# One load for two batches of records in the message passes of a graph network kernel

### Which function is being tuned?

```python
def spline_basis(pseudo):
    pos = pseudo * (KS - 1)
    i0 = jnp.clip(jnp.floor(pos), 0, KS - 2).astype(jnp.int32)
    frac = pos - i0
    combos = jnp.asarray(_COMBOS)
    basis = jnp.prod(jnp.where(combos[None] == 1, frac[:, None, :], 1.0 - frac[:, None, :]), axis=-1)
    idx = jnp.sum((i0[:, None, :] + combos[None]) * jnp.asarray(_STRIDES)[None, None, :], axis=-1)
    return (basis, idx)

def spline_conv(x, row, col, basis, idx, W, b):
    N = x.shape[0]
    Fout = W.shape[2]
    z = jnp.einsum('ni,kio->nko', x, W).reshape(N * K, Fout)
    gathered = z[col[:, None] * K + idx]
    msg = jnp.einsum('es,eso->eo', basis, gathered)
    out = jax.ops.segment_sum(msg, row, num_segments=N)
    deg = jax.ops.segment_sum(jnp.ones_like(msg[:, 0]), row, num_segments=N)
    return out / jnp.maximum(deg, 1.0)[:, None] + b
...
h = jax.nn.elu(spline_conv(h, row, col, basis, idx, stn2_w, stn2_b))   # 64 features
...
return spline_conv(x, row, col, basis2, idx2, conv_w, conv_b)          # 32 features
```

### What does the change do?

SyncE issues one load for two batches, of twice the size, into two neighbouring slots of the same four-slot ring: 112 loads in place of 224 in each pass. A load now waits until both slots are free, that is for the fold and the row numbers of the later one of the two batches that held them. There is one semaphore for a pair of slots in place of one for each slot. Nothing is changed in what VectorE, ScalarE, TensorE and GpSimd do, but for the semaphore that VectorE and ScalarE wait for.

```diff
-                loaded = [sem_in(c, f"loaded{n}") for n in range(R)]
+                loaded = [sem_in(c, f"loaded{q}") for q in range(R // 2)]
...
                     def _(sp):
-                        def load(k, t, n):
-                            sp.wait_ge(s_fold, k + 1)
-                            sp.wait_ge(s_idx, k + 1)
-                            sp.dma_start(cin[:, n, :, :].rearrange("p g w -> p (g w)"), view[:, ds(t * W, G * W)]).then_inc(loaded[n], 16)
                         with sp.Fori(0, NIC) as i:
-                            for n in range(R):
-                                load(i * R + n, i * STEP + n * G, n)
+                            for q in range(R // 2):
+                                k = i * R + 2 * q
+                                sp.wait_ge(s_fold, k + 2)
+                                sp.wait_ge(s_idx, k + 2)
+                                sp.dma_start(cin[:, 2 * q:2 * q + 2, :, :].rearrange("p n g w -> p (n g w)"),
+                                             view[:, ds(k * (G * W), 2 * G * W)]).then_inc(loaded[q], 16)
...
-                            v.wait_ge(loaded[n], 16 * (i + 1))
+                            v.wait_ge(loaded[n // 2], 16 * (i + 1))
...
-                                act.wait_ge(loaded[n], 16 * (i + 1))
+                                act.wait_ge(loaded[n // 2], 16 * (i + 1))
```

### Where does the old version spend its time?

One profiled execution on the slowest core, in us unless ns is written; L12 is line 12 of the kernel. 1 busy time (PEld: TensorE's weight loads), 2 busy tenths in 40 slices (PEclk: granted clock), 3 DMA queues, 4 the chain that ended last, 5 costly groups with the idle time before them and its releaser, 6 DMA issues. The chain is left out here.

```text
span 12477.5 us, 178799 instructions
## 1 busy us (share of the span) xinstructions
PE 6224.3 (50%) x43919; PEld 4958.7 (40%) x43932; DVE 5470.8 (44%) x10147; ACT 2311.9 (19%) x6702; POOL 6816.0 (55%) x6936
## 2 busy tenths in 40 slices
PE   5200266656777666644033536655554555643524
PEld 1100055546767444443022425534444444432423
DVE  9200365555555788856033423461112333543425
ACT  0000044433333111100021132201111111122030
POOL 0777367765777777726034170027777777444070
PEclk8555677775555788855555555575555555555555
DMA  9920022213333111149944342200000111134344
GB/s 354 167 32 5 21 74 83 83 64 104 104 102 105 45 53 53 49 55 166 142 104 116 86 155 46 41 12 14 14 14 17 28 28 28 35 108 119 82 153 80
DMA packets 1426903, 979.04 MB, mean 78 GB/s; under 512 B 1005919, under 2 KB 1279363, under 8 KB 1409099
## 3 DMA queue, kind: packets, MB, share of 16 engines
q1 hardware_dynamic: 915018, 523.31, 19.1%
q0 software_dynamic: 246144, 270.92, 7.0%
q10 hardware_dynamic: 265600, 183.22, 6.7%
HBM read 455.13 MB, written 560.15 MB: 81 GB/s over the span
## 5 line engine op out<-in xcount | busy, mean ns | idle before, releaser
L2506 POOL DMA_INDIRECT msg<-msg,idx x1792 | 1746.6, 975 | 591.9 <-issue 540.6
L2336 POOL DMA_INDIRECT cell<-rec,idx x944 | 929.3, 984 | 1106.5 <-ACT rec L2324 824.8
L984 POOL DMA_INDIRECT run_h<-rec,idx x816 | 799.8, 980 | 1224.8 <-ACT rec L968 1038.1
L665 DVE TENSOR_TENSOR oh<-iota_f,rd 128x512 bf16<-128x512 f32 (+1 forms) x1185 | 823.6, 696 | 1381.8 <-PE ps L2259 1008.0
L2059 POOL DMA_INDIRECT cell<-rec,idx x936 | 973.0, 1039 | 398.8 <-issue 283.9
L1736 POOL DMA_INDIRECT rec_d<-rec,idx x880 | 908.5, 1032 | 453.5 <-issue 266.2
L396 POOL DMA_INDIRECT rec_r<-sc_rec,sc_idx x832 | 817.1, 982 | 590.9 <-ACT sc_rec L387 306.7
L939 DVE TENSOR_SCALAR hot<-loc,lane_c 128x512 bf16<-128x512 bf16 x1088 | 392.3, 381 | 968.9 <-PE ps L954 920.7
L1055 PE MATMUL ps<-got,oh 128*128 128x33 bf16 x11328 | 587.9, 197 | 416.1 <-issue 241.2
L2486 PE MATMUL ps<-w_stn,hft 128*128 x1792 | 574.8, 477 | 409.1 <-ACT hft L2440 405.2
L2274 PE MATMUL ps<-h_rows,oht 128*128 x1888 | 450.9, 403 | 534.6 <-ACT oht L2281 534.5
(11 more groups left out here) (425 smaller groups left out, 14696.9 us busy)
## 6 DMA issues: line engine op xcount, KB each, us to landing
loc<-loc_s SPq DMA_DIRECT2D x136, 1024.0 KB
got<-rec_d SPq DMA_DIRECT2D x234, 416.0 KB
got<-run_h SPq DMA_DIRECT2D x708, 100.0 KB
rec_d<-padd ACTq DMA_DIRECT2D x4, 12480.0 KB
rec_d<-padd ACTq DMA_DIRECT2D x4, 12064.0 KB
cin<-cell SPq DMA_DIRECT2D x224, 136.0 KB, 2.1
cell<-rec,idx POOLq DMA_INDIRECT x1880, 2.5
msg<-msg,idx POOLq DMA_INDIRECT x1792, 2.2
```

Source lines behind the costliest of these rows:

```text
L665: return nc.vector.tensor_tensor(oh, bcast(iota_f[:, :].unsqueeze(1), [P, G, P]), bcast(local.unsqueeze(2), [P, G, P]), ALU.is_equal)
L984: nc.gpsimd.indirect_dma_start(out=out, out_offset=bass.IndirectOffsetOnAxis(ap=idx[:, u, m % HU:m % HU + 1], axis=0), in_=rec[:, m, :], i ...
L2336: nc.gpsimd.indirect_dma_start(out=cells, out_offset=bass.IndirectOffsetOnAxis(ap=idx[:, n, g:g + 1], axis=0), in_=rec[:, n, g, :], in_off ...
L2506: nc.gpsimd.indirect_dma_start(out=msgs, out_offset=bass.IndirectOffsetOnAxis(ap=idx[:, n, g:g + 1], axis=0), in_=msg[:, n, g, :], in_offs ...
```

### How fast was the old version?

| what | value |
|---|---|
| time, median of 3 runs | 12463.25 us |
| lowest and highest run | 12460.59 and 12478.07 us |
| profiled execution: its own time, its span | 12479.41 us, 12477.5 us |
| PE busy | 6224.3 us (50%) |
| DVE busy | 5470.8 us (44%) |
| ACT busy | 2311.9 us (19%) |
| POOL busy | 6816.0 us (55%) |
| mean DMA rate over the span | 78 GB/s |

### Faster or slower?

| | before | after |
|---|---|---|
| median | 12463.94 us (20 runs) | 12497.84 us (20 runs) |
| profiled execution, span | 12477.5 us | 12517.5 us |
| first pass, first to last indirect DMA of line 2506 | 1146.8 us | 1166.7 us |
| second pass, the same | 1145.5 us | 1167.4 us |

The account below looks back on a forecast made before the run. GpSimd was taken to bound both message passes, about 1,146 us each. Its rate would stay, so the terms summed to zero, with up to 1 us at each pass's start: 12,464 us, range 12,445 to 12,485.

Parts of the forecast that it names:

- GpSimd bounds both passes: Both message passes: four indirect DMAs of 0.975 us plus 0.30 us issue each, 5.12 us per batch, about 1,146 us per pass.
- The 30 and 20 us: GpSimd's idle time in the two passes beyond issue (261.5 of 292.8, 272.9 of 293.1 us), read as waits.
- the load has slack: Message passes: 11 us spare before GpSimd needs the message; 5 us still spare with the load 5.1 us later.
- The strongest way to a slower end: Both passes: late fold delays row numbers, GpSimd waits 1 us per pair, 224 us, 12,690 us; over 0.2% slower: 0.07.
- GpSimd's rate stays: Both message passes: GpSimd keeps its 5.12 us per batch, so the change sums to zero.
- The sum: Zero change over both message passes, with up to 1 us at each pass's start for a larger first load.
- 0.5 us for the larger load: Loads of both passes: perhaps 0.5 us more for double size, besides coming 5.1 us later, leaving 5 us spare.

### Why was the prediction wrong?

The prediction said 12,464 us, no change, with a range from 12,445 to 12,485. The kernel took 12,497.84 us, 1.0028 times the time before.

**The main cause.** VectorE's fold, a product of two SBUF operands, holds up a GpSimd indirect DMA when it has begun 0.06 to 0.53 us before it, and the change moved the folds into that phase. The number of indirect DMAs over 1.0 us rose from 7 to 138 of 1,792, the mean of all from 974 or 975 to 998 ns, and the two passes from 1146.8 and 1145.5 us to 1166.7 and 1167.4 us. The time by which the long ones exceed 0.974 us grew by 41.8 us, which is the growth of the two passes. With one operand of the fold kept in PSUM in the second pass, and everything else of the change left in, that pass went back to 1144.0 us with no long DMA. With the small loads of before and the fold shifted by two idle reductions, the second pass rose to 1213.2 us with no change to any load. Both of these were made in the second pass alone; for the first pass the cause rests on the same pattern of long DMAs and on this sum.

**Right: GpSimd bounds both passes.** The argument was that it is busy or issuing nearly all the time. Its idle time stayed at 293 us in the second pass, and its instructions grew by 41.7 us in both passes together, the profiled execution by 40.0 us. The 30 and 20 us that the prediction read as waits for row numbers or messages are, but for a few microseconds, one wait of 26.0 and one of 20.1 us at the start of the passes; inside them no gap was longer than 0.31 us.

**Right: the load has slack.** The argument was that loading one period later leaves 5 us until GpSimd needs the message. The message and the row numbers became the last releaser more often (53.7 us under ScalarE's label in the second pass, from 20.1), but no gap inside a pass was longer than 0.31 us. The strongest way to a slower end that was named, GpSimd waiting 1 us for each pair of batches, didn't happen. A lengthened instruction took its place.

**Wrong: "GpSimd's rate stays".** This is the step that failed. The sum took the 0.975 us of an indirect DMA as a constant of GpSimd. It is a constant only while no fold has begun 0.06 to 0.53 us before it; in that phase it took up to 1.48 us. The trace of before showed both signs: the longest indirect DMA took 1.477 us at a median of 0.974, and the fold was at the edge in 117 cases, begun 0 to 0.04 us before an indirect DMA, too late to hold it up. In the second pass alone there were 112 such cases and one collision. The kernel before stood right beside the bad phase, and that was luck.

**Why the phase moved.** A batch takes four beats of 1.28 us on GpSimd, and the load waits for the row numbers, which ScalarE writes when GpSimd's own sends have landed, so each fold recurs at much the same place in the beat. The change moved that place twice. The second fold of a pair no longer starts at a landing but right behind VectorE's own work on the batch before; in the second pass all 77 collisions are at these. The first fold follows a load that lands in 2.8 us instead of 2.1; in the first pass 59 of 61 collisions are at these. The later wait with loads of the old size cost 14.6 us, with 72 of its 74 long DMAs behind the second fold; in the first pass that is a phase which the changed kernel doesn't have. The prediction did reckon with 0.5 us for the larger load, a figure that none of its rows gives (it measured 0.7 us), but asked only whether it was late, and not where in the beat it would put the fold.

**Why so many folds sit at the edge.** The fractions' copy (line 2388) took over 0.2 us in 128 of 224 batches of the changed kernel's first pass, and each of these ended within 0.03 us of the end of the indirect DMA beside it. So it seems to be held up in its turn; no run took this apart. After it comes 0.25 us of VectorE's work, and GpSimd's next instruction follows after 0.30 us. So the fold starts about 0.05 us before the next indirect DMA, where 0.04 us costs the DMA nothing and 0.06 us costs it 0.50 us.

The Trainium skill, page "SBUF — State Buffer", section "Who interferes with whom", says that a VectorE instruction with two SBUF inputs takes a read port that it shares with GpSimd, that whoever comes first keeps it, and that one with at most one SBUF input, outside the modes that use two ports, does not contend. By that rule the fold with one operand in PSUM should leave GpSimd alone, and the traces agree: 58 covered starts without one long DMA. The page adds, as an inference, that such a product does not hold up the making of DMA descriptors. For indirect DMAs, whose row numbers lie in SBUF, the traces show 0.50 us of surplus in 63 of 63 cases at 0.06 to 0.11 us, so there the measurement decides.

**What stays open.** The larger load without the later wait has no run, and neither has the first pass with an operand of its fold in PSUM. What within the indirect DMA is held up, the reading of the row numbers or something else at its start, was not taken apart. Two SBUF operands alone are not enough: the small product of line 2391 (128x16, 0.18 us), which has two as well, was running when 106 indirect DMAs of the kernel before started, and none of these was long.

### What carries over to other kernels?

An engine that bounds a loop at a steady rate can still be slowed by an engine with time to spare, if the two share something: look at the longest instruction of the bounding engine beside its median, and at what ran on the other engine when it started. In a loop whose parts are released by one another's landings, a change of a wait or a latency moves phases even where it has slack, and the time can move by the number of collisions times their length. A fold with one operand in PSUM made the second pass insensitive to the phase; in the kernel before that was worth 1.5 us, and in the changed one 23 us.

### What was not expected of the hardware?

- The edge is sharp. Indirect DMAs that began 0 to 0.04 us after a fold were never long (257 cases in the two traces), and those at 0.06 to 0.11 us always were (65 cases), by 0.50 us. On the near side of the edge the fold took up to 0.76 us instead of 0.69.
- The contention seems to go both ways: a fold of 128x512 holds up an indirect DMA, and a copy of 128x12 that falls into an indirect DMA takes as much as 0.45 us instead of 0.17 and ends with it.
- VectorE's product of a PSUM and an SBUF operand (line 2405, 1.21 us) and its reduction (line 2410, 1.92 us) covered the starts of 487 indirect DMAs in the changed kernel's first pass, and none of these was long.
